# First pair's operands computed in place, setup in another order, and one PV bank for both quads of a half

**Profiler page.** How to read it: one execution, slowest core, us unless ns; L and a number is a source line. 1 busy time by engine, 2 the same in 40 slices (tenths; PEclk the granted TensorE clock), 3 DMA queues, 4 the chain that set the end, 5 groups by cost and what they waited for, 6 DMA issues and landing times.

```text
span 3072.5 us, 30937 instructions
## 1 busy us (share of the span) xinstructions
PE 2121.9 (69%) x8193; PEld 1079.3 (35%) x8193; DVE 2751.3 (90%) x2412; ACT 2906.7 (95%) x2091; POOL 239.3 (8%) x347
## 2 busy tenths in 40 slices
PE   2767777766767766767766667776677766677764
PEld 2433334333334333334333334333334333333331
DVE  3799899899999999899999999989999999889785
ACT  1899999999999999999999999999999999999995
POOL 1010100101010000100101010000100101010000
PEclk9999899999999999899999999989999999989996
DMA  4555555444555445555444555445555444555320
GB/s 80 147 108 110 110 123 126 91 104 106 110 129 116 96 101 111 109 122 126 92 102 106 110 129 117 96 100 111 109 122 128 92 101 103 110 127 118 80 64 20
DMA packets 101193, 327.32 MB, mean 107 GB/s; under 512 B 37787, under 2 KB 38818, under 8 KB 78498
## 3 DMA queue, kind: packets, MB, share of 16 engines
q1 hardware_dynamic: 73410, 243.81, 33.2%
q0 software_dynamic: 27360, 82.66, 15.9%
q10 hardware_dynamic: 384, 0.39, 0.0%
HBM read 216.08 MB, written 103.55 MB: 104 GB/s over the span
## 4 chain that ended last, share of the span: by engine, by line
ACT 51%; issue 23%; DVE 15%; PE 6%; SPq 3%; ACTq 1%; DMA 0%; DVEq 0%; POOL 0%; POOLq 0%
ACT sins L995 37%; DVE acc L1334 14%; ACT acc L1002 12%; PE ps L688 4%; PE ps L680 2%; ACT L1002 1%; SPq L429 1%; SPq L384 1%; ACTq L993 1%; SPq L377 0%; ACT hc L1008 0%; SPq L417 0%; PE ps L616 0%; ACT wa L1015 0%; SPq L419 0%
## 5 line engine op out<-in xcount | busy, mean ns | idle before, releaser
L995 ACT ACTIVATE sins<-ps 128x1536 f32<-128x1536 f32 (+1 forms) x1728 | 2313.8, 1498 | 55.2 <-DVE acc L1334 29.5
L680 PE MATMUL ps<-qt,kt 128*128 128x512 f32 x5120 | 1655.2, 433 | 609.0 <-ACT sins L995 557.7
L1334 DVE SCALAR_TENSOR_TENSOR acc<-acc,ratio,sins 128x2048 f32<-128x2048 f32 x768 | 1753.3, 2348 | 0.0
L680 PEld LDWEIGHTS ps<-qt,kt 128*128 128x128 f32 x5120 | 841.4, 190 | 1324.2 <-ACT sins L995 1172.5
L1334 DVE SCALAR_TENSOR_TENSOR acc<-sins,ratio 128x2048 f32<-128x2048 f32 x256 | 591.6, 2343 | 62.5 <-ACT sins L995 62.5
L688 PE MATMUL ps<-acc,v_s 128*32 128x512 f32 x2048 | 324.2, 754 | 292.5 <-ACT acc L1002 290.7
L1002 ACT ACTIVATE acc<-acc,alpha_s 128x2048 f32<-128x2048 f32 x256 | 490.9, 1991 | 0.4
L688 PEld LDWEIGHTS ps<-acc,v_s 128*32 128x32 f32 x2048 | 55.7, 121 | 549.1 <-ACT acc L1002 429.5
L1216 DVE COPY o_sb<-ps 128x512 f32<-128x512 f32 x64 | 44.3, 692 | 132.4 <-ACT sins L995 98.1
L895 POOL DMA_DIRECT2D q_image<-q_hi x60 | 35.1, 584 | 1378.7 <-DMA kt<-k_image 1325.8
L898 POOL DMA_DIRECT2D k_image<-k_sp x180 | 100.7, 567 | 3.9 <-issue 3.9
(11 more groups left out here) (125 smaller groups left out, 734.8 us busy)
## 6 DMA issues: line engine op xcount, KB each, us to landing
qt<-q_image SPq DMA_DIRECT2D x504, 320.0 KB, 5.9
q_image<-q_hi POOLq DMA_DIRECT2D x60, 640.0 KB, 12.6
kt<-k_image SPq DMA_DIRECT2D x252, 128.0 KB, 6.8
k_image<-k_sp POOLq DMA_DIRECT2D x180, 128.0 KB, 15.8
q_image<-q_lo POOLq DMA_DIRECT2D x30, 640.0 KB, 13.1
oT_scratch<-o_sb SPq DMA_DIRECT2D x256, 16.0 KB
hc<-oT_scratch SPq DMA_DIRECT2D x16, 256.0 KB, 2.7
xc<-x_scratch SPq DMA_DIRECT2D x16, 256.0 KB, 2.8
```

The costliest lines, as they stand in the source:

```text
L680: mm = nc.tensor.matmul(ps[:, (s % SETS) * BANKS_SET + i, :], kt[:, slot, a, P * kb:P * (kb + 1)], qt[:, slot, f, :], start=True, stop=True)
L995: act.activation(ring[:, at:at + hi - lo, :], ps[:, bank:bank + hi - lo, :], ACT.Sin, scale=-TWO_PI_DOWN).then_inc(b_sin, 1)
L1334: ins = nc.vector.scalar_tensor_tensor(out=acc[:, unit, :], in0=before, scalar=ratio[:, h, f - 1:f], in1=sins[:, m % SINS, :], op0=ALU.mul ...
```

**Old kernel.**

| what | us |
|---|---|
| median of three executions (3071.43 to 3076.71) | 3071.57 |
| the profiled execution, and its span | 3074.34, 3072.5 |
| ScalarE busy | 2906.7 (95%) |
| VectorE busy | 2751.3 (90%) |
| TensorE busy | 2121.9 (69%) |
| sines L995, 1728 | 2313.8 |
| additions L1334, 1024 | 1753.3 + 591.6 |
| copies of PV banks L1216, 64 | 44.3 (0.692 each) |
| `q_hi` L1155 and `q_lo` L1159, one operation of 128x512 | 0.501 and 0.752 |
| first sine of the program starts at | 81.96 |
| 24 copies of queries for the first two pairs, sync queue L429 | issued from 43.73 to 78.77 |
| six writes of 640 KB (queries) and twelve of 128 KB (keys) of row 0's image, sync queue L377 and L384 | issued from 79.03 to 110.16 |

**Task.**

```python
# x: (16, 512, 128), 16 heads of 8, FREQS = 31, 37, 41, 43, 47
x = x + 0.5 * ffn(layernorm(x))            # ffn(h) = tanh(h @ W1 @ W2 @ W3 + bias)
x = x + attn(layernorm(x))
x = x + 0.5 * ffn(layernorm(x))

# attn:
q, k, v = heads(x @ W.T + b)
sim = (q @ k.T) / sqrt(8) / (abs(temperature) + 0.1)
scores = sum over f of alpha[h, f] * sin(2 pi * sim / freq_f + phi[h, f])
w = sigmoid(scores);  w = w / (sum(w) + 1e-10)
out = (w @ v) @ Wo.T + bo;  out = (out - mean) / sqrt(var + 1e-5) * gamma + beta
```

**Change tried.** The operands of pair 0 are no longer copied from split tensors. TensorE projects row 0 a second time with weights whose columns are laid out as the operands' rows (`wqk_x`, made by a product with a selection matrix of the constants), and VectorE rounds and combines the result straight into `qt` and `kt` of slot 0. Pair 1 keeps its copies: twelve of queries on the sync queue, twelve of keys on GpSimd's. The keys of row 0's image are written by GpSimd's queue. Weights come on two queues under semaphores of their own, the constants for the image are staged in another buffer, and side work of row 0's first half has other places. Both quads of a half go to one PV bank (16 of each 32 partitions a quad), by a slice of the padded values that is shifted by 16 columns for the second; there is one copy for each half in place of two, and its ten stores follow it.

```diff
-            first_pair_constants(0)
+            sp.wait_ge(s_staged, 3)
             first_pair_constants(1)
+            sp.dma_start(q_d[:, 3 * HD:R]..., q_const...).then_inc(b_cst, 16)
             sp.wait_ge(b_step, SPLIT_STEPS)
-            first_pair_queries(0)
             first_pair_queries(1)
...
+            def round_first(slot, src, scale):
+                return nc.vector.tensor_scalar(rounded[:, slot, :].bitcast(F32R), src, scale, None, ALU.mult).then_inc(x_m, 1)
+            def first_keys(a):
+                side = slice(P // 2 * a, P // 2 * (a + 1))
+                nc.vector.scalar_tensor_tensor(out=kt[side, 0, a, :], in0=xk_x[side, :], scalar=cst[side, C_KALL:C_KALL + 1],
+                                               in1=rounded[side, NF, :], op0=ALU.mult, op1=ALU.subtract).then_inc(x_k, 1)
+            def first_queries(f):
+                round_first(f, xq_x, lo_x[:, f:f + 1])
+                dve.wait_ge(x_m, f + 2)
+                nc.vector.scalar_tensor_tensor(out=qt[:, 0, f, :], in0=xq_x, scalar=all_x[:, f:f + 1],
+                                               in1=rounded[:, f, :], op0=ALU.mult, op1=ALU.subtract).then_inc(x_q, 1)
...
+            first_queries(0)
+            first_keys(1)
+            first_queries(1)
             take_keys(0, BK_B)
             take_queries(0)
+            first_queries(2)
             split(0, first=True)
+            first_queries(3)
+            first_queries(4)
             first_normalise(1, 1)
...
-                nc.vector.tensor_copy(o_sb[:, slot, :], ps[:, (BK_B, BK_A)[slot], :]).then_inc(b_o, 1)
+                nc.vector.tensor_copy(o_sb[:, half, :], ps[:, BK_B, :]).then_inc(b_o, 1)
...
-                    mm = nc.tensor.matmul(ps[R * g:R * (g + 1), bank, :], v_s[:, t, q * G + g, :],
-                                          acc[:, (q % QPH) * G + g, L * t:L * (t + 1)],
-                                          start=(t == 0), stop=(t == TC - 1))
+                    at = (half * UNITS + g * QPH) * R + RQ * q
+                    mm = nc.tensor.matmul(ps[R * g:R * (g + 1), BK_B, :], v_flat[:, t, at:at + R],
+                                          acc[:, q * G + g, L * t:L * (t + 1)],
+                                          start=(q == 0 and t == 0), stop=(q == QPH - 1 and t == TC - 1))
...
-                    if first and m == 6:
+                    if first and m == 16:
                         take_keys(1, BK_A)
-                    if first and m == 11:
+                    if first and m == 20:
                         take_queries(1)
-                    if m == 10:
-                        if first:
-                            for r in range(FIRST):
-                                dve.wait_ge(f_stx[r], 16)
+                    if first and m == 28:
+                        for r in range(FIRST):
+                            dve.wait_ge(f_stx[r], 16)
```

More of the change, by code:

```diff
@@ L46, in constants @@
     c[0:2, C_BG], c[0:2, C_BB] = (-1, 1), (0, 1)
+    a, sign, part = np.arange(P) // (2 * R), np.arange(P) // R % 2, np.arange(P) // HD % (R // HD)
+    const, minus = part == 3, np.where(sign == 1, -1.0, 1.0)
+    for row in range(P):
+        if const[row]:
+            c[a[row], C_SELX + row] = r[row] < 2
+        else:
+            c[HD * a[row] + r[row], C_EXP + row] = 1.0
+    for to, of in ((C_PHIGX, C_PHIG), (C_PHIBX, C_PHIB), (C_MROWX, C_MROW)):
+        c[:, to] = np.where(const, c[:, of], 0)
+    c[:, C_QLO] = part == 1
+    c[:, C_QHL] = ~const
+    c[:, C_KLO] = np.where(part == 2, minus, 0)
+    c[:, C_KALL] = np.where(const, np.where(sign == 1, c[:, C_KC1], c[:, C_KC0]), minus)
+    c[:, C_ONE] = const
     return c
@@ L86, in build @@
         phi_s = sb("phi_s", [P, NF])
+        phi_gx = sb("phi_gx", [P, NF], F32R)
+        phi_x = sb("phi_x", [P, NF])
+        lo_x = sb("lo_x", [P, NF])
+        all_x = sb("all_x", [P, NF])
         ones = sb("ones", [P, P])
@@ L169, in build @@
         VH = D // HALVES
-        s_w = sem("weights_loaded")
+        s_ident = sem("identity_loaded")
+        s_cst = sem("other_constants_loaded")
+        s_w1, s_w2, s_w3 = (sem(f"ffn_weight_{n}_loaded") for n in (1, 2, 3))
+        s_wqk = sem("query_key_weights_loaded")
+        s_wvo = sem("value_output_weights_loaded")
+        s_bias = sem("bias_rows_loaded")
+        s_qkps = sem("query_key_weights_in_psum")
         s_const = sem("consts_loaded")
@@ L180, in build @@
         s_tab_step = sem("setup_table_step")
-        s_setup = sem("setup_done")
+        s_setup = sem("query_key_weights_copied")
+        s_brow = sem("bias_rows_split")
+        x_kps = sem("first_pair_keys_in_psum")
+        x_qps = sem("first_pair_queries_in_psum")
+        x_take = sem("first_pair_biased")
+        x_m = sem("first_pair_rounded")
+        x_k = sem("first_pair_keys_ready")
+        x_q = sem("first_pair_queries_ready")
         f_x = [sem(f"first_x_loaded_{r}") for r in range(FIRST)]
@@ L235, in build @@
         b_o = sem("b_pv_copied")
-        b_st = [sem(f"b_heads_stored_{slot}") for slot in range(QPH)]
+        b_st = [sem(f"b_heads_stored_{half}") for half in range(HALVES)]
         b_den = sem("b_denominators_loaded")
@@ L274, in by_token, with by_head, by_bank_row @@
             return ps[:, bank, :].rearrange("p (t d) -> p t d", t=TC)
+        def by_head(src, half):
+            return src[:, VH * half:VH * (half + 1)].rearrange("p (q g d) -> p q g d", q=QPH, g=G)
+        def by_bank_row(dst, half):
+            return dst[:, VH * half:VH * (half + 1)].rearrange("p (g q d) -> p q g d", g=G, q=QPH)
         block = ctx.enter_context(nc.Block())
@@ L297, in build @@
         PAIR_DMAS = 6
-        FIRST_DMAS = 32
+        FIRST_DMAS, FIRST_KEY_DMAS = 20, 12
+        KEY_STEPS = 6
+        QUERY_IMAGE, KEY_IMAGE = 3, 6
         LAST = B - 1
@@ L361, in _ @@
             sp.dma_start(bqk[:, 1:2], bk.rearrange("(p a) -> p a", a=1)).then_inc(s_const, 16)
+            for n, w in enumerate((Wv, Wo)):
+                sp.dma_start(wnat[:, 2 + n, :], w).then_inc(s_wvo, 16)
             sp.dma_start(xa[:, :, :], x[FIRST].rearrange("(p t) d -> p t d", t=TC)).then_inc(a_x, 16)
[L364 to L367, removed]
             def write_queries(n, part):
@@ L396, in load_pair @@
                 if pair % PAIRS_HALF == 0 and isinstance(n, int) and n == 0:
-                    sp.wait_ge(b_img0[pair // PAIRS_HALF], IMAGE_DMAS * 16)
+                    sp.wait_ge(b_img0[pair // PAIRS_HALF], QUERY_IMAGE * 16)
+                    sp.wait_ge(b_img0k[pair // PAIRS_HALF], KEY_IMAGE * 16)
                 elif pair % PAIRS_HALF == 0:
@@ L438, in _ @@
                 sp.sem_inc(b_ld[slot], PAIR_DMAS * 16)
-            write_image(0, 0)
-            write_image(0, 1)
+            for part in range(HALVES):
+                write_queries(0, part)
             sp.wait_ge(b_cst, IMAGE_CONSTS * 16)
[L442 to L449, removed]
+            sp.wait_ge(b_img0[0], QUERY_IMAGE * 16)
+            sp.wait_ge(b_img0k[0], KEY_IMAGE * 16)
+            for half in range(HALVES):
+                sp.sem_inc(b_st[half], STORE_CREDIT)
             sp.sem_inc(c_st, STORE_CREDIT)
@@ L461, in next_pair, with store_heads @@
                     load_pair(i + 1, pair + 2 - PAIRS)
-            def store_heads(i, q):
-                sp.wait_ge(b_o, i * NQ + q + 1 + COPY_CREDIT)
+            def store_heads(i, half):
+                sp.wait_ge(b_o, i * HALVES + half + 1 + COPY_CREDIT)
                 alone(sp, "sync")
[L467 to L471, removed]
+                for q in range(QPH):
+                    at = half * UNITS + q * G
+                    for g in range(G):
+                        sp.dma_start(oT_d[bass.ds(i, 1), (at + g) * HD:(at + g + 1) * HD, :].rearrange("o d l -> d (o l)"),
+                                     o_sb[R * g + RQ * q:R * g + RQ * q + HD, half, :]).then_inc(b_st[half], 16)
+                    row_at = RQ * q + HD
+                    sp.dma_start(den_d[bass.ds(i, 1), at:at + G, :].rearrange("o h l -> h (o l)"),
+                                 o_sb[row_at:row_at + R * (G - 1) + 1:R, half, :]).then_inc(b_st[half], 16)
             def spread_row(d, i):
@@ L477, in load_denominators @@
             def load_denominators(i):
-                for slot in range(QPH):
-                    sp.wait_ge(b_st[slot], (i + 1) * HALVES * STORES * 16 + STORE_CREDIT)
+                for half in range(HALVES):
+                    sp.wait_ge(b_st[half], (i + 1) * STORES * 16 + STORE_CREDIT)
                     alone(sp, "sync")
@@ L536, in row @@
                 next_pair(i, 0)
+                if first:
+                    for r in range(FIRST):
+                        sp.wait_ge(f_xb[r], 1)
+                        sp.dma_start(x1_d[r], px[r]).then_inc(f_stx[r], 16)
                 if not first:
@@ L640, in first_feed_forward @@
             def first_feed_forward(r, bank):
+                pe.wait_ge(s_brow, 1)
+                fill_bias(bank, 1)
```

(157 more changed lines are left out.)

246 lines of the change are left out of this document (125 added, 121 removed).

**After the run.** New time over old: 0.9953, so close to no change.

| | before | after |
|---|---|---|
| median, us (range) | 3071.57 (3070.93 to 3076.71, 5 runs) | 3059.24 (3055.42 to 3061.13, 5 runs) |
| ratio to before | 1 | 0.9953 (95% interval 0.994 to 0.9966) |
| span of the profiled execution | 3072.5 | 3056.4 |
| first sine starts | 81.96 | 64.13 |
| first addition starts | 88.10 | 70.61 |

The kernel became 12.3 us faster by the medians (16.1 us by the two profiled spans), a third of the 37.3 us forecast, and outside the range. The table says where: all of the gain is there when the first sine starts (17.8 us), it is 18.5 after the first half, 18.9 at the start of the last sigmoids, and 2.9 of it are lost behind the last copy (18.96 at the copy, 16.10 at the last store).

The account below looks back on a forecast made before the run. It took the kernel as a short serial setup, then 32 halves in which ScalarE and VectorE pace each other. Sum: 38.6 + 6.6 - 6 - 1.9 = 37.3 us less, 3034 us, range 3024 to 3045.

Parts of the forecast that it names:

- The step that failed: Setup: after the change nothing of pair 0 waits for a DMA; before, TensorE stood 38.85 us for the query copies.
- The start of the additions, 49.5 us: Setup: VectorE gets about 9.7 us more work, projections come 1.5 us earlier, so additions begin 38.6 us earlier.
- The stalls of row 0, 6 us new against 6.58 us gone: Row 0: 6 us of new stall at pairs 1 and 2; VectorE's 6.58 us stand for the store of x1 goes.
- the 0.6 forecast: Row 0 after the first addition: 6.6 us from VectorE's vanished stand, less 6 us of new stall.
- The reckoning of 1.47 us a copy: Sync queue in setup: twelve copies at the old 1.47 us each end near 60, just in time for pair 1.
- The middle, nothing: Within a half: the PV copy that disappears is not on the path, so nothing is counted.
- The way to the other side: Each of 32 halves: shared PV bank makes TensorE late, 1.5 us a half, 48 us, about 3082; slower had chance 0.02.
- The end, 1.9 us more: After the last copy: all ten stores follow it where five did, another 1.29 and 0.58 us, 1.9 in all.

**Why the prediction was wrong.**

The prediction was 3034 us (3024 to 3045); 3059.24 was measured.

**The main cause.** The step that failed was that after the change nothing of pair 0 (the first two heads, whose operands are now computed in place) waits for a DMA. The data of pair 0 do not, and they were ready for the first four sines at 28.59 us. But TensorE also waits on a slot's load counter, and the sync engine adds pair 0's share of it in program order behind the twelve query copies of pair 1. They took from 38.02 to 60.93 us to issue, so TensorE stood 34.76 us and began at 61.13. With only the two increments moved ahead of the copies, TensorE began at 30.08, the first addition at 45.58 in place of 70.61, and the kernel took 3045.73 us. The gain that the change as made does bring, 17.5 us at the first addition, is about what twelve fewer copies (22.9 us of issuing for 35.0) and their earlier start (38.02 for 43.73) save on the sync queue: the last copy was issued at 78.77 before and at 60.93 now, 17.8 us earlier. It is not that the copies stopped mattering; there are half as many of them.

**The start of the additions, 49.5 us.** I had them begin when VectorE would be through with the setup. It was through 6.0 us earlier, when the ratio table ended at 43.47: the projections began 6.9 us earlier (19.52 for 26.45) where I had taken 1.5, and from there to the table VectorE's work took 8.8 us more than before, where I had taken 9.7. In the kernel as changed none of this was the bound.

**The stalls of row 0, 6 us new against 6.58 us gone.** I took 6 us of new stall at pairs 1 and 2 (the next four heads), and counted on VectorE's stand of 6.58 us for a store to go. That stand did go. In the kernel as changed, the gain went from 17.5 us at the first addition to 18.5 at the end of the first half, near the 0.6 forecast, but only because everything had waited for the copies already. Where the additions do start early, the term is much too small: with the increments moved, 42.5 us of lead over the kernel before at the first addition (45.58 for 88.10) were 31.0 at the end of the half (134.14 for 165.13), 11.5 lost in place of none. Pair 1's copies landed 10.37 us after TensorE wanted them. The reckoning of 1.47 us a copy was off too: with half as many, they took 1.9 us each. I had them ready near 60; with the increments moved they were issued by 62.15 and TensorE went on at 66.80, when they had landed. And I counted on additions from 49.5 on being busy with pair 0 long enough, but the additions were not what wanted pair 1 first: sines run ahead of them, by up to six in the ring, and ScalarE stood 10.84 us. With the twelve copies left out as well, the kernel took 3033.54 us, so the two steps together are about as large as the miss: 13.5 us for the place of the increments and 12.2 for the copies, against 25.2. That this kernel stands where my forecast stood is in part chance, as its additions began at 43.81 and not at 49.5.

**Why the copies are slow.** This stays open. Each of the query copies moves 80 KB to 8 partitions and took 1.9 us, while writes of 640 KB to the image took 0.6 to 2.4 us each to issue. Moving the 1.8 MB of constants out of their way changed their 22.9 us to 21.5 in one kernel, and 22.3 us to 23.0 in the one with the increments moved, so those writes are not the reason. The key image writes of GpSimd's queue are a rival for a part, and no run moved them. They were issued from 40.70 to 47.45, and the two copies that took 7.69 us began at 42.51. With the increments moved it was 42.50 to 49.25, and 7.62 us from 44.26 on; with the copies left out, two 640 KB writes took 7.24 us in that place. In the kernel before, whose key image writes came behind all the copies, no single copy took more than 1.74 us. My estimate from these rows, if the key writes are the reason, is that they cost about 4 us (7.69 less twice 1.74), most of the difference between 12 copies at 1.9 and at 1.47 us; the 1.47 itself they do not explain. The Trainium skill, "DMA: Bandwidth & Descriptors", rules for kernel authors ("Use all 16 engines"), says that the slowest dimension of the access pattern sets over how many of the 16 DMA engines a DMA is spread, which would be at most 8 here. The trace of the kernel before agrees as far as it goes: from 44 to 78 us, with 24 such copies queued without a gap, the sync engine's queue kept 47.2% of sixteen engines busy for 1.89 MB. No view counts the engines, and no run here used another shape.

**The middle, nothing.** I counted nothing for the copy of a PV bank that each half saves, as VectorE has waiting time around it. Right. One copy of 0.69 us a half less lowered VectorE's copies from 44.3 to 22.1 us and moved no wait of ScalarE (17.3 and 12.2 us before, 17.5 and 12.3 after, over the same 21 halves). The copy that is left just stood longer, 4.06 us for 3.21. With the shared bank alone, on the kernel before, the time was 1.0005 of before (0.9995 to 1.0015).

**The way to the other side, TensorE late at each of the 32 halves by the shared PV bank.** It did not come about: that would have cost 48 us, and the shared bank alone took 3074.79 us against 3073.17.

**The end, 1.9 us more, as all ten stores now follow the last copy.** Right in kind, too small: 2.9 us. The five further stores took 2.8 us to issue, not 1.9, as the second four took 2.18 us where the first four took 1.30.

The parts add up to the profiled difference: 17.5 at the first addition, 1.0 in the first half, 0.4 from there to the last copy, less 2.9 behind it, is 16.0 of 16.1 us. The medians give 12.3, as the profiled execution of before was 2.8 us above its median and that of after 1.0 below.

**What to carry to other kernels.**

Taking data out of a queue does not free the consumer if a counter that it also waits for is raised further down in the same queue: list every semaphore of the first consumer, and for each the instruction that raises it and what stands ahead of that in program order. When a serial setup is shortened, the next resource in line is wanted sooner by the same time, so cost its readiness against the new start and not the old one. Work that fills an engine's waiting time is worth nothing when removed, and work moved behind the last result is paid in full.

**What was not expected of the hardware.**

- A DMA-issuing engine is held by its own DMAs. Two of the query copies stood on the sync queue for 7.69 us, and a semaphore increment, 17 ns long by itself, could not pass them.
- Halving the number of copies did not halve their time: 24 took 35.0 us with 24 small key copies beside them on another queue, 12 took 22.9 with 12 small key copies and twelve 128 KB writes beside them.
- TensorE's granted clock differed between the traces in stretches in which it did little or nothing: 1.00 from 36 to 78 us before (TensorE busy for 1.12 us of them), 0.50 from 28 to 61 us after (busy for none), so 2.4 and 1.2 GHz. Yet the first angles behind the stand ran alike: 632 ns a matmul before and 628 after, 2.90 us for the first six in both, against 433 on the mean of the program. So no part of the result can be put down to the recorded difference. With the increments moved, TensorE had stood 1.91 us in place of 34.76, and its first angles ran at 397 ns.
